# One ring of four PSUM banks for the fills of a decoder kernel, query parts added on VectorE, and a quarter of the softmax scaling on ScalarE

**Profiler page.** One profiled execution on the slowest core, in us unless ns is written; L12 is line 12 of the kernel. 1 busy time (PEld: TensorE's weight loads), 2 busy tenths in 40 slices (PEclk: granted clock), 3 DMA queues, 4 the chain that ended last, 5 costly groups with the idle time before them and its releaser, 6 DMA issues. The chain is left out here.

```text
span 2920.1 us, 80983 instructions
## 1 busy us (share of the span) xinstructions
PE 2776.2 (95%) x26408; PEld 2447.4 (84%) x26408; DVE 2311.1 (79%) x7881; ACT 1978.6 (68%) x5719; POOL 1362.4 (47%) x1436
## 2 busy tenths in 40 slices
PE   8889999999999999999999999999999999999996
PEld 6668888888888888888888888888888888888885
DVE  5478888878888888888877888887888877887773
ACT  4367767767776776777667667766776776676663
POOL 4454444535444453544445454544444453545440
PEclk9999999999999999999999999999999999999997
DMA  5212132333213324221333222143213233110110
GB/s 163 73 37 82 63 107 76 133 98 109 82 63 107 114 82 138 83 82 63 122 102 127 81 91 82 63 141 128 83 64 106 76 133 99 54 31 23 38 26 21
DMA packets 140063, 251.67 MB, mean 86 GB/s; under 512 B 14718, under 2 KB 78728, under 8 KB 138632
## 3 DMA queue, kind: packets, MB, share of 16 engines
q1 hardware_dynamic: 139224, 249.36, 26.0%
q10 hardware_dynamic: 688, 0.39, 0.0%
HBM read 137.72 MB, written 80.55 MB: 75 GB/s over the span
## 5 line engine op out<-in xcount | busy, mean ns | idle before, releaser
L904 PE MATMUL project<-w_qkv,xT 128*128 128x512 f32 x3456 | 892.0, 402 | 16.6 <-DVE with_sin L1275 11.8
L904 PEld LDWEIGHTS project<-w_qkv,xT 128*128 128x128 f32 x3456 | 621.9, 188 | 154.9 <-issue 12.4
L1179 POOL TENSOR_SCALAR sums_sq<-sums_sq 128x8 f32<-128x8 f32 x384 | 92.2, 240 | 1243.8 <-DVE sums_sq L1270 1238.3
L1124 ACT ACTIVATE probs<-probs,shift 128x128 f32<-128x128 f32 x1536 | 595.2, 390 | 73.6 <-DVE shift L1343 73.2
L1343 DVE CUSTOM_DVE_ANT_0 probs<-score,mask,query_scale 128x128 f32<-128x128 f32 x1536 | 439.8, 347 | 161.4 <-PE score L996 150.6
L959 PE MATMUL wide<-nT,w_up 128*128 128x256 f32 x3456 | 478.9, 288 | 13.8 <-ACT gates L1105 3.6
L959 PEld LDWEIGHTS wide<-nT,w_up 128*128 128x128 f32 x3456 | 439.8, 191 | 44.7 <-ACT gates L1105 24.0
L1355 DVE TENSOR_SCALAR probs<-probs,sums 128x128 f32<-128x128 f32 x1536 | 426.6, 341 | 13.6
L1073 ACT ACTIVATE with_sin<-project 128x512 f32<-128x512 f32 x384 | 230.5, 600 | 188.8 <-PE project L904 188.5
L1188 POOL TENSOR_TENSOR sums_sq<-sums_sq,half 128x8 f32<-128x8 f32 x192 | 321.4, 1674 | 16.0
L1185 POOL TENSOR_TENSOR query_scale<-sums_sq,half 128x8 f32<-128x8 f32 x192 | 317.7, 1655 | 22.2 <-POOL sums_sq L1179 12.3
(11 more groups left out here) (119 smaller groups left out, 4656.4 us busy)
## 6 DMA issues: line engine op xcount, KB each, us to landing
w_parts_scratch<-staging SPq DMA_DIRECT2D x120, 519.0 KB, 3.0
staging<-in_w_next SPq DMA_DIRECT2D x60, 519.0 KB, 5.0
w_qkv<-w_parts_scratch SPq DMA_DIRECT2D x20, 1536.0 KB, 9.2
v_mid<-v SPq DMA_DIRECT2D x192, 128.0 KB, 2.3
w_up<-w_parts_scratch SPq DMA_DIRECT2D x20, 682.0 KB, 6.3
y_in<-y_scratch SPq DMA_DIRECT2D x48, 256.0 KB, 3.7
res<-y_scratch SPq DMA_DIRECT2D x48, 256.0 KB, 2.7
y_scratch<-res SPq DMA_DIRECT2D x40, 256.0 KB, 4.1
```

The lines of the kernel that those rows point to most:

```text
L904: last = pe.matmul(project[(x - 1) % 2][:], xT[a][:, h, t * P:(t + 1) * P], w_qkv[w][:, h, c, g, :], start=(h == 0 and (a, w) == PASSES[0] ...
L1124: last = act.activation(probs[:, k, cols], probs[:, k, cols], ACT.Exp, bias=shift[:, k, i:i + 1], scale=-1.0, accum_out=sums[:, k, i:i + 1])
```

**Timings so far.**

| what | value |
|---|---|
| median of three runs | 2921.83 us (2921.08 to 2923.07) |
| the profiled execution, its own time | 2921.92 us |
| its span in the profile | 2920.1 us |
| TensorE matmul busy | 2776.2 us, 95% |
| TensorE weight load busy | 2447.4 us, 84% |
| VectorE busy | 2311.1 us, 79% |
| ScalarE busy | 1978.6 us, 68% |
| GpSimd busy | 1362.4 us, 47% |
| granted TensorE clock, mean | 0.988 of full |

**Reference program.**

```python
def attn_layer(x, Wqkv, qs, ksc, Wo):          # 16 heads of 64, window 64
    q, k, v = heads(split(x @ Wqkv))
    q, k = l2norm(q) * qs, l2norm(k) * ksc
    q = q * cos * scale + rotate_half(q) * sin * scale
    k = k * cos * inv + rotate_half(k) * sin * inv
    return local_attention(q, k, v) @ Wo        # softmax over a window's keys
def ffn_layer(x, g, bln, W1, b1, W2, b2):
    hg = layernorm(x, g, bln) @ W1 + b1
    a, gate = split(hg, 2, -1)
    return a * gelu(gate) @ W2 + b2
# shift_tokens before each, residual sums after each
```

**Change tried.**

- Four PSUM banks (`ring`) take every fill except scores, mix and the accumulator: units, turns, inputs, turned probabilities, layer norm transposes, gates and values, 36 a slot, in the order of PE_ORDER, each in the next bank. One item, the last turned pair, takes the bank two further on. A fill waits for the last reader of the fill before it in that bank. Each kind of fill has its own semaphores.
- VectorE adds a query's two parts after rotating it; its turn is four transposes.
- Two of a slot's eight pairs of heads, (0, 1) and (3, 0), are scaled by ScalarE; VectorE still makes their reciprocals (*inverse*).
- The lists of items of the four engines are rearranged, and the first slot with a feed-forward is unrolled from its loop. The explicit load of the exponential's table is dropped.

```diff
 PE_ORDER = [
-    ("scores", 0), ("mix", 3), ("unit", 1, 0), ("unit", 1, 1), ("project_out", 0), ("unit", 1, 2), ("unit", 1, 3),
-    ("turned", 0, 0), ("project_out", 1), ("turned", 0, 1), ("turn", 1, 0), ("turn", 1, 1),
-    ("scores", 1), ("mix", 0), ("turn", 1, 2), ("unit", 1, 4), ("unit", 1, 5), ("turn", 1, 3), ("turned", 1, 0), ("norm_turn",),
-    ("input",), ("turned", 1, 1),
-    ("scores", 2), ("mix", 1), ("unit", 0, 0), ("unit", 0, 1), ("gate", 0), ("turned", 2, 0), ("unit", 0, 2), ("gate", 1),
-    ("unit", 0, 3), ("turned", 2, 1), ("gate", 2),
-    ("scores", 3), ("mix", 2), ("value", 0), ("turn", 0, 0), ("unit", 0, 4), ("value", 1), ("down", 0), ("turn", 0, 1),
-    ("turn", 0, 2), ("value", 2), ("down", 1), ("turned", 3, 0), ("unit", 0, 5), ("turn", 0, 3), ("turned", 3, 1), ("down", 2),
+    ("scores", 0), ("mix", 3), ("unit", 1, 0), ("unit", 1, 1), ("unit", 1, 2), ("project_out", 0), ("unit", 1, 3),
+    ("project_out", 1), ("turned", 0, 0), ("turned", 0, 1), ("turn", 1, 1),
+    ("scores", 1), ("mix", 0), ("unit", 1, 5), ("unit", 1, 4), ("turn", 1, 0), ("turn", 1, 3), ("turned", 1, 0), ("turn", 1, 2),
+    ("input",), ("turned", 1, 1), ("norm_turn",),
+    ("scores", 2), ("mix", 1), ("unit", 0, 0), ("gate", 0), ("gate", 1), ("unit", 0, 1), ("gate", 2), ("value", 0),
+    ("unit", 0, 2), ("turned", 2, 0), ("unit", 0, 3), ("turned", 2, 1),
+    ("scores", 3), ("mix", 2), ("value", 1), ("down", 0), ("unit", 0, 5), ("value", 2), ("turn", 0, 2), ("turn", 0, 1),
+    ("down", 1), ("unit", 0, 4), ("turn", 0, 3), ("turned", 3, 0), ("turn", 0, 0), ("down", 2), ("turned", 3, 1),
 ]
...
-        project = [ctx.enter_context(nc.psum_tensor(f"project{i}", [P, GROUP], FP32)) for i in range(2)]
+        ring = [ctx.enter_context(nc.psum_tensor(f"ring{i}", [P, GROUP], FP32)) for i in range(RING)]
-        turned = ctx.enter_context(nc.psum_tensor("turned", [P, GROUP], FP32))
-        wide = ctx.enter_context(nc.psum_tensor("wide", [P, 2, TOKENS], FP32))
...
                 elif kind == "turn":
-                    pe.wait_ge(rotated if u % 2 else parts_ready, rotation(m, g, u))
-                    bank_free(x, m)
+                    if u % 2:
+                        pe.wait_ge(rotated, rotation(m, g, u))
+                    else:
+                        pe.wait_ge(query_added, m * 4 + 2 * g + u // 2 + 1)
+                    bank_free(s, item)
                     for p in range(4):
                         cols = slice(p * P, (p + 1) * P)
-                        if u % 2:
-                            last = pe.transpose(bank[:, cols], with_cos[:, u, cols], ident[:])
-                        else:
-                            pe.matmul(bank[:, cols], with_cos[:, u, cols], ident[:], start=True, stop=False, is_transpose=True)
-                            last = pe.matmul(bank[:, cols], with_sin[:, u, cols], ident[:], start=False, stop=True, is_transpose=True)
+                        last = pe.transpose(bank(item)[:, cols], with_cos[:, u, cols], ident[:])
...
# VectorE, in rotate:
+                    if c == 0:
+                        dve.wait_ge(parts_ready, k)
+                        dve.tensor_tensor(with_cos[:, u, :], with_cos[:, u, :], with_sin[:, u, :], ALU.add).then_inc(query_added, 1)
...
# ScalarE:
+            def scale_probs(s, k, j):
+                H = s.first_head(k)
+                act.wait_ge(sums_inverted, H + 2 * j + 2)
+                for h in (2 * j, 2 * j + 1):
+                    for i in range(TILES):
+                        cols = slice(i * P, (i + 1) * P)
+                        last = act.activation(probs[:, h, cols], probs[:, h, cols], ACT.Copy, scale=sums[:, h, i:i + 1])
+                last.then_inc(probs_scaled[j], 1)
```

More of the change, by code:

```diff
@@ L35 @@
 BAND = TILES * P
-FILLS = 22
-DVE_READS = 2
 ROTATIONS = 8
-WIDE_FILLS = 7
+RING = 4
 WEIGHT_PIECES = (6, 6, 4, 3, 3, 3)
@@ L78 @@
[L78 to L81, removed]
@@ L82 @@
-    ("split_high", 1, 0), ("turn", 0, 0), ("split_high", 1, 1), ("unit", 0, 4), ("out", 2), ("value", 1), ("exp", 3, 1),
-    ("turn", 0, 1), ("turn", 0, 2), ("value", 2), ("copied", 3, 0), ("unit", 0, 5), ("turn", 0, 3), ("copied", 3, 1),
+    ("out", 3), ("unit", 1, 0), ("unit", 1, 1), ("exp", 0, 0), ("exp", 0, 1), ("unit", 1, 2), ("scale", 0, 1),
+    ("split_high", 0, 0), ("split_high", 0, 1), ("unit", 1, 3), ("copied", 0, 0), ("copied", 0, 1), ("turn", 1, 1),
+    ("exp", 1, 0), ("exp", 1, 1), ("unit", 1, 5), ("unit", 1, 4), ("turn", 1, 0), ("turn", 1, 3), ("copied", 1, 0),
@@ new lines @@
+    ("turn", 1, 2), ("out", 0), ("input",), ("copied", 1, 1), ("norm_turn",), ("exp", 2, 0), ("unit", 0, 0), ("exp", 2, 1),
+    ("gate", 0), ("unit", 0, 1), ("gate", 1), ("out", 1), ("gate", 2), ("split_high", 1, 0), ("unit", 0, 2), ("copied", 2, 0),
+    ("value", 0), ("copied", 2, 1), ("unit", 0, 3), ("split_high", 1, 1), ("out", 2), ("exp", 3, 0), ("value", 1),
+    ("unit", 0, 5), ("exp", 3, 1), ("scale", 3, 0), ("turn", 0, 2), ("value", 2), ("turn", 0, 1), ("unit", 0, 4),
+    ("copied", 3, 0), ("turn", 0, 3), ("turn", 0, 0), ("copied", 3, 1),
@@ L91 @@
-    ("scale", 3, 0), ("value", 2), ("scale", 3, 1), ("low", 2), ("out", 2), ("split_low", 1, 0), ("split_low", 1, 1),
-    ("residual",),
+    ("mask", 0, 0), ("mask", 0, 1), ("out", 3), ("rotate", 1, 0), ("rotate", 1, 1), ("scale", 0, 0), ("inverse", 0, 1),
+    ("rotate", 1, 2), ("add_out",), ("rotate", 1, 3), ("mask", 1, 0), ("mask", 1, 1), ("norm_stats",), ("scale", 1, 0),
+    ("scale", 1, 1), ("norm_apply",), ("split_low", 0, 0), ("split_low", 0, 1), ("out", 0), ("input",), ("mask", 2, 0),
@@ L93 @@
+    ("norm_turn",), ("mask", 2, 1), ("rotate", 0, 0), ("scale", 2, 0), ("scale", 2, 1), ("rotate", 0, 1), ("value", 0),
+    ("out", 1), ("rotate", 0, 2), ("mask", 3, 0), ("low", 0), ("rotate", 0, 3), ("value", 1), ("mask", 3, 1), ("low", 1),
+    ("inverse", 3, 0), ("out", 2), ("value", 2), ("low", 2), ("scale", 3, 1), ("residual",), ("split_low", 1, 0),
+    ("split_low", 1, 1),
 ]
 POOL_ORDER = [
-    ("rotate", 1, 0), ("rotate", 1, 1), ("rotate", 1, 2), ("rotate", 1, 3), ("norm_stats",), ("rotate", 0, 0), ("rotate", 0, 1),
@@ L96 @@
-    ("norm_turn",), ("rotate", 0, 2), ("rotate", 0, 3),
+    ("rotate", 1, 0), ("rotate", 1, 1), ("rotate", 1, 2), ("rotate", 1, 3), ("norm_stats",), ("norm_turn",), ("rotate", 0, 0),
+    ("rotate", 0, 1), ("rotate", 0, 2), ("rotate", 0, 3),
 ]
 SHIFT_WIDE = 112
+ODD_FILL = ("turned", 3, 1)
 UNIT_AT, TRANSPOSE_AT = [{}, {}], [{}, {}]
+RING_FILLS, RING_BANK = [], []
+_next = 0
 for _item in PE_ORDER:
     if _item[0] in ("unit", "turn"):
-        _g, _u = _item[1:]
-        (UNIT_AT if _item[0] == "unit" else TRANSPOSE_AT)[_g][_u] = len(UNIT_AT[_g]) + len(TRANSPOSE_AT[_g]) + 1
@@ L105 @@
-UNITS_DONE = [max(UNIT_AT[g].values()) for g in range(GROUPS)]
-TURNS_DONE = [max(TRANSPOSE_AT[g].values()) for g in range(GROUPS)]
-VALUES_DONE = [max(UNIT_AT[g][4], UNIT_AT[g][5]) for g in range(GROUPS)]
-ROTATED_AT = {2 + 10 * g + UNIT_AT[g][u]: (g, u) for g in range(GROUPS) for u in range(4)}
+        _at = (UNIT_AT if _item[0] == "unit" else TRANSPOSE_AT)[_item[1]]
+        _at[_item[2]] = len(_at) + 1
+    if _item[0] in ("unit", "turn", "turned", "input", "norm_turn", "gate", "value"):
+        for _half in range(HALVES if _item[0] == "input" else 1):
+            RING_FILLS.append((_item, _half))
+            if _item == ODD_FILL:
+                RING_BANK.append((_next + RING // 2) % RING)
+            else:
+                RING_BANK.append(_next)
+                _next = (_next + 1) % RING
@@ new lines, with bank_of, is_filled, fill_before @@
+assert _next == 0
+VALUES_DONE = [max(UNIT_AT[g][4], UNIT_AT[g][5]) for g in range(GROUPS)]
+def bank_of(item, half=0):
+    return RING_BANK[RING_FILLS.index((item, half))]
+def is_filled(n, item):
+    kind = item[0]
+    if kind in ("unit", "turn"):
+        return 0 <= n < STEPS if item[1] else -1 <= n < STEPS - 1
+    if kind == "input":
+        return -1 <= n < STEPS - 1
+    if kind == "turned":
+        return 0 <= n < STEPS
+    return 1 <= n <= STEPS
+def fill_before(n, item, half=0):
+    at, slots = RING_FILLS.index((item, half)), 0
+    j = at
+    while slots > -3:
+        j -= 1
+        if j < 0:
+            j, slots = j + len(RING_FILLS), slots - 1
+        if RING_BANK[j] == RING_BANK[at] and (not isinstance(n, int) or is_filled(n + slots, RING_FILLS[j][0])):
+            return n + slots, RING_FILLS[j]
+    return None
@@ L147, in does @@
         kind = item[0]
-        if kind in ("scores", "mask", "exp", "scale", "turned", "copied"):
+        if kind in ("scores", "mask", "exp", "inverse", "scale", "turned", "copied"):
             return self.attend
@@ L165, in run_slots @@
     slot(Slot(0, ffn=False, next_batch=1))
+    slot(Slot(1, next_batch=2, ffn_batch=0, chunk=0))
     for layer in range(DEPTH):
-        with eng.Fori(1, BATCH - 1) as b:
+        with eng.Fori(1 if layer else 2, BATCH - 1) as b:
```

(138 more changed lines are left out.)

66 lines of the change are left out of this document (27 added, 39 removed).

**Outcome.** The kernel now needs 6.0% less time.

The kernel after takes 2746.22 us (2745.01 to 2748.03), against 2921.45 us before: a ratio of 0.9401, with a 95% interval from 0.9385 to 0.9417.

The account below looks back on a forecast made before the run. The prediction took TensorE to bound the layers. From 2922 us it subtracted 84 us for removed transposes and 5 us for gaps, giving about 2833 us, with a range of 2785 to 2885 us.

Parts of the forecast that it names:

- TensorE's gaps closed and opened as nearly even: TensorE in the layers: gaps closed by banks and shared scaling nearly balance gaps opened by the change, with 5 us gained.
- the wait for the scaling: TensorE's largest gap in the layers: turned probabilities wait for their scaling, 41.2 us.
- the help from interchangeable banks and from scaling on two engines: TensorE's gaps: four interchangeable banks and scaling run on two engines should close some of the wait for scaled probabilities.
- the idle of the profile: TensorE's gaps in the layers: 31.8 us in a thousand, about 84 us over the 2650 us of layers.
- the price of the matmuls: Query's turn on TensorE: 768 transposes removed, one starting every 0.11 us, worth 84 us, all on the bounding engine.
- The even exchange on VectorE: VectorE: gets 192 additions at 0.688 us, 132 us, and loses 384 scalings at 0.341 us, 131 us; its sum stays.
- ScalarE's 384 scalings: ScalarE: scalings taken from VectorE cost at most 150 us at 0.390 us each; its share rises to about 0.78.
- The way to the other side: Ring fills wait for slow readers four fills back: 2 us in each of 48 slots, 96 us; slower had chance 0.08.

**Why the prediction was wrong.**

**The main cause.** The kernel went from 2921.45 to 2746.22 us mainly because the ring of four PSUM banks and the new order of the engines' lists of items together closed TensorE's gaps: with these two alone, all matmuls and scalings where they had been, the kernel took 2799.16 us against 2918.33 us, 119 us less. The rest, 53 us, came from the two moves of work together: a query's addition from TensorE to VectorE, and a quarter of the scalings from VectorE to ScalarE.

**The step that failed.** The prediction took TensorE's gaps closed and opened as nearly even, with 5 us gained. Closing them was worth 119 us. It named the right suspects (TensorE's gaps, the wait for the scaling) and then gave them almost no weight, by an assumption that it drew from no row. It also expected the help from interchangeable banks and from scaling on two engines, and did not look at the lists of items. Neither banks nor order helped alone. The ring in the old order (with the addition on VectorE) took 3033.68 us, against 2975.90 us with the old banks; the new order with the old banks (with both moves of work) took 3292.64 us. Moving the scalings alone on top of ring and order gave 5 us, inside the intervals. A second term was off the other way: the matmuls taken away were put at 84 us, all of it gained, and only 48 us came with the addition alone, 53 us with the scalings moved too.

**Why the gaps held more than their idle time.** The prediction bounded the gaps by the idle of the profile, 84 us over the layers. Ring and order won more than that. The layers run in 48 slots, rounds of the lists of items. In the 46 between the second start of a slot and the last, TensorE's gaps of over 0.15 us fell from 1.59 to 0.16 us a slot, 66 us, but the time fell by 116 us. Measured from the start of each item of TensorE's list to the start of the next, five places of the old list explain it. They are the places where TensorE waited for VectorE's scaling (1.38 us then, 0.54 us with ring and order, 38 us in 46 slots), for the normalised rows (1.09 to 0.45 us, 29 us), twice for a rotation that keeps a bank busy (0.82 to 0.35 us and 1.26 to 0.87 us, 39 us), and for ScalarE to read the gate before (1.70 to 1.39 us, 14 us). In each of the five, what released TensorE came within 0.2 us of its start in 39 to 46 of the 46 slots. Together that is 121 us; all other items took 4 us more. So much of the waiting is not idle in the profile. Four lines of the kernel before show how a wait hides (start, duration, idle before):

```profile
1535.92 0.60 PE L1008 MATMUL turned<-ident,probs 128*128 128x128 f32 x4
1536.67 1.64 PE L904 MATMUL project<-w_qkv,xT 128*128 128x512 f32 x6 [0.15 <-DVE with_sin L1275]
...
1541.05 0.60 PE L1008 MATMUL turned<-ident,probs 128*128 128x128 f32 x4
1541.41 1.67 PE L959 MATMUL wide<-nT,w_up 128*128 128x256 f32 x12
```

The same four transposes hold TensorE for 0.36 us when the next item is ready (1541.05 to 1541.41) and for 0.75 us when it waits for VectorE (1535.92 to 1536.67). The profile calls 0.15 us of the 0.39 us idle, since the modelled ends of the last transposes cover the rest. The Trainium skill, in "Perfetto Trace Analysis", section "Tensor Engine Instruction (MATMUL, LD_WEIGHTS)", says that TensorE's end times are estimated and not observed; these lines agree. In the same place with the ring and the new order alone the two starts are 0.36 us apart:

```profile
1539.24 0.60 PE L1066 MATMUL ring<-ident,probs 128*128 128x128 f32 x4
1539.60 1.63 PE L964 MATMUL ring<-w_qkv,xT 128*128 128x512 f32 x6
```

Not all of the 121 us are waits: a neighbour of another kind moves a start by about 0.1 us, as six matmuls of a unit take 1.39 us behind long matmuls and 1.46 to 1.50 us behind short ones. The granted clock, which fell three times for 3.4 us in these slots before and never with ring and order, is an estimated 5 us of the difference, if each costs 1.6 us, as one did in the kernel before with the addition on VectorE alone (3.68 us for scores and mix that take 2.08 us).

**What held and what did not: the price of the matmuls.** The prediction priced 768 transposes at 84 us by their starts, and not at their 178.5 us of busy time. That price was right. In the kernel after with the addition back on TensorE, the query's turn that takes 0.44 us after starts eight matmuls in 0.87 us, between the same neighbours:

```profile
1523.08 0.27 PE L981 MATMUL ring<-ident,with_cos 128*128 128x128 f32 x1
...
1523.85 0.27 PE L982 MATMUL ring<-ident,with_sin 128*128 128x128 f32 x1
1523.95 0.60 PE L948 MATMUL ring<-ident,y_in 128*128 128x128 f32 x4
```

So 0.43 us a query, 83 us for 192. But only 48 us of it reached the time (2793.93 us with the addition on TensorE, 2746.22 us after), where the prediction counted all of it. TensorE ran ahead and met new waits in front of two turned pairs, which need VectorE's scaling. The key's turn before one of them went from 0.50 to 0.83 us from start to start (15 us in 46 slots), and the input before the other from 0.44 to 0.70 us (12 us), as in the kernel after from 1501.20 to 1501.92. Without ScalarE's help with the scaling the first grew to 1.18 us and only 6 us arrived, within the intervals. In the kernel before the same move cost 57 us (2975.90 us against 2918.76 us).

**The even exchange on VectorE.** The prediction set 132 us of additions against 131 us of scalings. It came out less even: the additions took 156 us (0.813 us each), and the 384 scalings given up were worth about 109 us at the 0.285 us of those left. ScalarE's 384 scalings were priced at 0.390 us and took 0.391 us.

**The way to the other side** was a ring in which fills wait for a unit's slow readers, at about 2930 us. With the old order this happened (57.7 us of such waits on gates and values, in the kernel of 3033.68 us). With the ring and the new order no gate or value waits for a rotation.

**What to carry to other kernels.**

On a full engine the idle time in the profile was not the price of its waits (66 us against 116 us here): compare the starts of the same item where it waits and where it doesn't, and then read the lists of both engines side by side to see whether a different order could put ready work into the gap. Choose buffers and order together: here four banks in the old order cost 58 us, the new order with the old banks made the slowest kernel of all, and together they won 119 us. Work taken from the busiest engine was won here only once the engine that got it was no longer the one that the busiest waited for: it took a second move, away from that engine, before the first one paid.

**What the runs showed of the hardware.**

An addition of two 128x512 SBUF operands on VectorE took 0.69 us at best, but its mean after was 0.813 us. Of 192 additions, 57 took over 0.75 us (up to 1.57 us), and each of these overlapped one of GpSimd's 128x512 additions or products by 0.24 us or more; the other 135 overlapped them by at most 0.19 us. In the kernel before with the addition alone, one took 1.88 us while GpSimd added a bias (VectorE's timeline, then GpSimd's):

```profile
1517.49 1.88 DVE L1278 TENSOR_TENSOR with_cos<-with_cos,with_sin 128x512 f32<-128x512 f32 x1
```

```profile
1517.56 1.27 POOL L1209 TENSOR_TENSOR res<-res,b_down 128x512 f32<-128x512 f32 x1
```

The Trainium skill, in "SBUF — State Buffer", section "Who interferes with whom", says that a VectorE instruction with two SBUF inputs contends with a GpSimd instruction that reads SBUF. These overlaps agree for 128x512. Of the 135 short additions, 124 ran almost wholly beside a GpSimd instruction on 128x8 values, and none of the 124 took over 0.70 us: beside so small an operand no contention shows.

The granted TensorE clock was 1.00 in the stretch from 1000 to 2000 us before and after, and 0.97 with the new order on the old banks, where TensorE was busy for only 863 of the 1000 us. In the 46 slots between the second start and the last the clock fell from its level of 2.4 GHz to that of 1.2 GHz for 3.4 us at a time: three times before, 29 times with the addition on VectorE alone, 24 times with the ring in the old order, 46 times with the new order on the old banks, and never in the four kernels with both ring and new order. So the three slow kernels, those with the most idle on TensorE (2.81 to 8.76 us a slot), also paid in clock.
